# A graph attention layer on 100,000 nodes: the logits of the edge pass as a row, with the attention vector as weights

## The chip, the cores and the metric

The kernel runs on one core of a Trainium2 chip. The metric is device time in microseconds (us). The engines are named as in the profile: PE is TensorE, DVE is VectorE, ACT is ScalarE, POOL is GpSimd and SP is SyncE.

## What is computed

A graph of 100,000 nodes with 64 features each is given with 50,000 edges `src`, `dst` (sorted by `dst`) and 32 attributes of each edge. Two GATv2 layers run on `h = relu(layernorm(x))`, and `x` is added at the end:

```
def _gatv2(x, src, dst, eattr, W, b, We, att, bias, n_nodes):
    xl = x @ W + b
    m = leaky(xl[src] + xl[dst] + eattr @ We)     # max(v, 0.2 v)
    logits = m @ att
    mx = segment_max(logits, dst);  e = exp(logits - mx[dst])
    denom = segment_sum(e, dst);    alpha = e / denom[dst]
    return segment_sum(xl[src] * alpha[:, None], dst) + bias
```

Each node also has an edge to itself, whose attributes are the mean of the attributes of its incoming edges.

## The kernel before

128 partitions hold 392 edges each, in order of `dst`. A turn handles 8 edges per partition (1024 edges), so there are 49 turns (`U`), and each tile of a turn is 128 x 512 (8 edges of 64 features). The stages are: counts and index setup; a dense pass over all nodes; the **edge pass**, layer 1, which the change is about; a seam that joins segments across partitions; a backward pass of VectorE; layer 2 over the same 49 turns.

In the edge pass each engine has its own instruction stream, a loop over turns written out by hand, and the streams meet in semaphores only. Since each engine works in order, the order in `turn(k, ...)` of each engine is the schedule:

- POOL gathers the rows of the source nodes, 8 indirect DMAs a turn (line 534), into `RING`, seen as `GX` with 4 slots. Before it fills a slot again it waits for the first step of `aggregate` (line 690) of the turn that used it.
- PE: `logit_rows(k)` makes the pre-activations of the edge in `pM` (lines 1532, 1535) and of the node's own edge in `pS` (1541, 1543). `turn_rows(k+1)` transposes the gathered rows (1435), the destination rows and the edge attributes (1429). `logits(k)` (1455) multiplies each block of 128 edges, **as weights**, with a [128, 2] attention vector: for each of `pM` and `pS` four blocks, twice (relu part and linear part), 16 matmuls with 2 columns each. `z_dst(k)` (1552, 1554) makes the destination's features. The matmuls are f32, and each shows as two records.
- ACT: `leaky_rows(k)` reads `pM` and `pS` twice each, `Relu` and `Identity` (1333, 1334), since max(v, 0.2 v) = 0.8 relu(v) + 0.2 v, with the factors in `attr`. Then `exps`, and the copies of the transposed rows out of PSUM, and `norm_dst(k+2)`, 8 small activations (1353).
- DVE: `softmax_logits(k-1)` (667 to 677) first; then woven with each other `edge_attrs(k+2)` (from the copy at 1009 on), `mean1(k-2)` (`aggregate`, 690 to 717, and 1049), and `both_sides(k+1)` (1035), which adds transposed source and destination rows.
- SP loads destination rows and edge attributes three turns ahead (the latter at line 421, once the transposes of two turns earlier are done) and stores results.

## Time and profile before

| | |
|---|---|
| median of 3 runs | 2422.5 us (2415.67 to 2422.98) |
| the profiled execution: time, span | 2431.87 us, 2430.2 us |
| busy in the span: PE, DVE, ACT, POOL | 1558.8, 1449.4, 884.3, 1659.3 us |
| mean granted clock of PE | 0.753 |

The profiled execution is a single one, 9.4 us above the median, and its rows are all from that one. Busy time is a sum over stages that have different limits, so the page is read by stage below. A granted clock of 1.00 is 2.4 GHz and 0.50 is 1.2 GHz.

### The profile page before, as it was taken

The numbers are of one execution on the slowest core, as the hardware profiler recorded it, in microseconds if no ns is written. First come the engines' busy times: TensorE is split into PE (matmuls) and PEld (weight loads), VectorE is DVE, ScalarE is ACT, GpSimd is POOL, SyncE is SP. The second block draws the span as 40 slices with busy tenths as digits, with TensorE's granted clock in tenths as the row PEclk, the third lists the DMA queues.
The fourth block names the chain that finished last, engine by engine and source line by source line (L and its number), as shares of the span: only waits on it lengthen the run. The fifth ranks groups of instructions, "written<-read, shape, count | busy, mean of one in ns | idle before, by whom it ended". The sixth has DMA issues, their size and how long they took to land.

```text
span 2430.2 us, 40265 instructions
## 1 busy us (share of the span) xinstructions
PE 1558.8 (64%) x10985; PEld 1325.9 (55%) x10985; DVE 1449.4 (60%) x5367; ACT 884.3 (36%) x2170; POOL 1659.3 (68%) x1606
## 2 busy tenths in 40 slices
PE   4776576667599999999993000038654444578883
PEld 1332455555478888888882000038654444467873
DVE  7999676666546666667766555545433333346565
ACT  0000888999655554656650000012211111122221
POOL 7770577777266676777761777727777777777777
PEclk9998788888777877889885555567766666677776
DMA  6110499999744544545541444423222222233331
GB/s 209 26 24 0 160 315 313 317 315 317 265 128 132 146 140 137 151 151 153 155 149 53 130 112 121 113 87 108 74 74 75 75 74 75 62 102 105 105 102 54
DMA packets 187164, 328.30 MB, mean 135 GB/s; under 512 B 42289, under 2 KB 60497, under 8 KB 186916
## 3 DMA queue, kind: packets, MB, share of 16 engines
q1 hardware_dynamic: 136214, 264.02, 31.4%
q0 software_dynamic: 50560, 62.84, 11.6%
q8 instruction: 55, 0.90, 0.1%
q14 instruction: 65, 0.53, 0.1%
q10 hardware_dynamic: 270, 0.00, 0.0%
HBM read 155.85 MB, written 180.03 MB: 138 GB/s over the span
## 4 chain that ended last, share of the span: by engine, by line
POOL 30%; issue 23%; PE 20%; DVE 11%; DMA 7%; ACT 5%; SPq 3%; DVEq 1%; POOLq 0%
POOL out L538 17%; POOL RING L534 13%; PE pL L1455 6%; DMA out<-BIG 4%; ACT BIG L1284 4%; DVE RING L826 3%; PE pY L1552 2%; PE pW L1532 2%; DVE RING L828 2%; PE pT L1435 2%; PE pW L1535 2%; DMA BIG<-in_x 2%; DVE stats L898 1%; SPq L356 1%; PE pW L1541 1%
## 5 line engine op out<-in xcount | busy, mean ns | idle before, releaser
L534 POOL DMA_INDIRECT RING<-table,src_i x392 | 428.2, 1092 | 218.3 <-issue 111.5
L534 POOL DMA_INDIRECT RING<-in_x,dsti x392 | 399.3, 1019 | 209.5 <-issue 123.1
L538 POOL DMA_INDIRECT out<-BIG,sca_i x392 | 415.2, 1059 | 158.0 <-issue 119.2
L534 POOL DMA_INDIRECT RING<-table,zi x392 | 399.9, 1020 | 119.5 <-issue 119.5
L1624 PE MATMUL pW<-ident,RING 128*128 128x128 f32 x392 | 120.0, 405 | 532.1 <-issue 531.9
L1333 ACT ACTIVATE BIG<-pW,zb 128x512 f32<-128x512 f32 x196 | 134.8, 688 | 860.0 <-PE pW L1626 582.8
L1455 PEld LDWEIGHTS pL<-attr,BIG 128*128 128x128 f32 x3136 | 378.9, 201 | 23.0 <-issue 23.0
L1455 PE MATMUL pL<-attr,BIG 128*128 128x2 f32 x3136 | 380.7, 256 | 15.1 <-PE pW L1633 15.1
L1624 PEld LDWEIGHTS pW<-ident,RING 128*128 128x128 f32 x392 | 96.2, 302 | 534.3 <-issue 534.2
L1284 ACT ACTIVATE BIG<-BIG,nmr,rstd 128x64 f32<-128x64 f32 x784 | 265.0, 431 | 274.5 <-DVE nmd L962 274.5
L1435 PE MATMUL pT<-ident,BIG 128*64 128x128 f32 x1568 | 126.2, 311 | 127.2 <-ACT BIG L1284 127.0
L1256 DVE TENSOR_TENSOR BIG<-BIG 128x512 f32<-128x512 f32 x49 | 33.9, 692 | 273.6 <-DMA out<-BIG,sca_i 272.7
L1435 PEld LDWEIGHTS pT<-ident,BIG 128*64 128x64 f32 x1568 | 98.7, 155 | 158.7 <-ACT BIG L1284 134.9
L1471 PE MATMUL pY<-RING 128*128 128x392 bf16 x784 | 149.1, 334 | 53.5 <-DVE RING L828 53.4
L667 DVE TENSOR_TENSOR_SCAN m_all<-far,m_all,pL 128x8 f32<-128x8 f32 (+1 forms) x98 | 22.5, 230 | 265.9 <-PE pL L1455 262.7
L826 DVE TENSOR_SCALAR RING<-rcnt,den_all 128x784 bf16<-128x784 f16 x392 | 166.1, 424 | 1.2 <-PE pY L1471 1.1
L898 DVE BATCH_NORM_STATS2 stats<-BIG 128x6 f32<-128x64 f32 x784 | 101.7, 210 | 107.8 <-DMA BIG<-in_x 107.8
L1232 DVE SCALAR_TENSOR_TENSOR BIG<-BIG,notlast 128x64 f32<-128x64 f32 x391 | 111.9, 286 | 87.1 <-DVE BIG L1232 75.0
L1471 PEld LDWEIGHTS pY<-RING 128*128 128x128 bf16 x784 | 69.4, 99 | 133.1 <-DVE RING L828 91.5
L1353 ACT ACTIVATE BIG<-BIG,nmd,rsd 128x64 f32<-128x64 f32 x392 | 134.7, 432 | 11.9 <-DMA BIG<-xd_all 11.9
L1334 ACT ACTIVATE BIG<-pW,zb 128x512 f32<-128x512 f32 x196 | 133.4, 681 | 0.0
L1320 ACT ACTIVATE EX<-DX 128x32 f32<-128x32 f32 x98 | 22.4, 228 | 288.0 <-DVE DX L677 288.0
(311 smaller groups left out, 3419.3 us busy)
## 6 DMA issues: line engine op xcount, KB each, us to landing
table<-BIG SPq DMA_DIRECT2D x97, 516.0 KB
BIG<-xd_all SPq DMA_DIRECT2D x98, 256.0 KB, 3.2
st_all<-ST SPq DMA_DIRECT2D x98, 256.0 KB, 2.2
BIG<-in_x SPq DMA_DIRECT2D x97, 256.0 KB
out<-BIG SPq DMA_DIRECT2D x97, 256.0 KB
xd_all<-RING SPq DMA_DIRECT2D x49, 256.0 KB, 5.1
el_all<-EL SPq DMA_DIRECT2D x49, 256.0 KB, 3.3
table<-BIG SPq DMA_DIRECT2D x49, 256.0 KB
```

The lines of the kernel that those rows point to most:

```text
L534: pool.indirect_dma_start(out=to, out_offset=None, in_=rows_of, in_offset=bass.IndirectOffsetOnAxis(ap=index, axis=0)).then_inc(signal, 16)
L538: pool.indirect_dma_start(out=rows_of, out_offset=bass.IndirectOffsetOnAxis(ap=index, axis=0), in_=frm, in_offset=None, bounds_check=limit ...
L826: dve.tensor_scalar(OH[:, q, c, 0:2 * LO], iota_lo, lo_f[:, bass.ds(g * CG + c, 1)], None, ALU.is_equal)
L898: last = dve.bn_stats(stats[:, q, (2 + 2 * i) * T + t, :], XD[:, k % XN, t, :])
L1284: last = act.activation(TD[:, r, b, t, 0:D], XD[:, k % XN, b * T + t, :], ACT.Relu, bias=nmr[:, j % 2, c], scale=rstd[:, j % 2, c])
L1333: act.activation(mz[:, 2 * i, :], ps_i, ACT.Relu, bias=zb[:, layer:layer + 1])
L1334: act.activation(mz[:, 2 * i + 1, :], ps_i, ACT.Identity, bias=zb[:, layer:layer + 1]).then_inc(s[("mz_m", "mz_s")[i]], 1)
L1353: last = act.activation(H[:, r, t, :], XR[:, r, t, :], ACT.Relu, bias=nmd[:, c], scale=rsd[:, c])
L1435: last = pe.matmul(to[t % 2 * D:(t % 2 + 1) * D, t // 2 * P:(t // 2 + 1) * P], tile_[:, t, :], ident[:, :], start=True, stop=True)
L1455: last = pe.matmul(pL[:, c:c + 2], mz[:, 2 * i + h, j * P:(j + 1) * P], attr[:, layer, h, :], start=(h == 0), stop=(h == 1))
L1471: last = pe.matmul(pY[:, h, 0:LO], OH[:, q, c, 2 * LO:OHW], OH[:, q, c, h * LO:(h + 1) * LO], start=(isinstance(g, int) and g + c == 0), s ...
L1624: pe.matmul(pM[:, c], zs[:, c], ident[:, :], start=True, stop=False)
```

## The change

Layer 1 only; layer 2 keeps its logits. The leaky rows are made as max(v, 0.2 v): ACT writes 0.2 (v + bias) (`fifths`), DVE then takes the maximum of that and v + bias from PSUM (`leaky_max`). PE multiplies them with the attention vector as the weights (`logit_row`): two matmuls with 512 columns make `pS[0:4]`, a [4, 512] row of logits. ACT copies it to `LR` (`logit_row_out`), and PE turns it back with four matmuls against a 4x4 identity (`logits_turned`), in the turn after. The copy of the edge attributes moves from DVE to ACT, with its wait for the load, and the orders of the PE, ACT and DVE turns change.

```diff
-AT_STEPS = 4
+AT_STEPS = 3
@@ SP
-                    wait(sp, s["attr_step"], (k + 2) * AT_STEPS + 3, s["sp_went_on"])
+                    wait(sp, s["attr_step"], (k + 2) * AT_STEPS + 2, s["sp_went_on"])
-                    wait(sp, s["rows2_done"], k - 1, s["sp_went_on"])
+                    wait(sp, s["rows_s"], U + k - 1, s["sp_went_on"])
@@ DVE, setup
+            link(dve, "setup", dve.tensor_scalar(zb02[:, :], zb[:, 0:1], NEG_SLOPE, None, ALU.mult))
+            link(dve, "setup", dve.memset(atts[:, :, :], 0.0))
+            for i in range(2):
+                link(dve, "setup", dve.tensor_copy(atts[:, i, 2 * i:2 * i + 2], attp[:, 0, :]))
...
-            link(dve, "setup", dve.tensor_tensor(gmap, cum, own_z, ALU.add), s["gmap_ready"], 1)
+            link(dve, "setup", dve.tensor_tensor(gmap, cum, own_z, ALU.add))
@@ DVE, edge_attrs
-                dve.wait_ge(s[f"ea_in{r}"], dma_uses(k, r))
-                dve.tensor_copy(Va.rearrange("p f t -> p t f"), EA[:, r, :, :]).then_inc(step, 1)
-                yield
-                dve.wait_ge(step, base + 1)
+                dve.wait_ge(s["attrs_spread"], 2 * k + 1)
...
+            def leaky_max(k):
+                for i, (ps_i, made) in enumerate(((pM, "mz_m"), (pS, "mz_s"))):
+                    dve.wait_ge(s["fifths_made"], 2 * k + i + 1)
+                    if known(k, 1):
+                        dve.wait_ge(s["lrow_made"], k)
+                    dve.scalar_tensor_tensor(out=mz[:, 2 * i, :], in0=ps_i, scalar=zb[:, 0:1], in1=mz[:, 2 * i + 1, :],
+                                             op0=ALU.add, op1=ALU.max).then_inc(s[made], 1)
+                    yield
@@ DVE, turn
-                if known(k, 1) and under(k, U + 1):
-                    weave(softmax_logits(dve, k - 1, 1 - r, k - 1))
...
-                    chains.append(chain([None] * 6, both_sides(k + 1, 1 - r)))
-                weave(*chains)
+                for c in (mean, attrs, mean, leaky, mean, leaky, soft, attrs, mean, soft, mean, soft, attrs, both):
+                    next(c, None)
+                weave(mean, attrs, leaky, soft, both)
@@ ACT
+            def fifths(k):
+                for i, (ps_i, made, taken) in enumerate(((pM, "rows_m", "mz_m"), (pS, "rows_s", "mz_s"))):
+                    act.wait_ge(s[made], k + 1)
+                    if known(k, 1):
+                        act.wait_ge(s[taken], k)
+                    act.activation(mz[:, 2 * i + 1, :], ps_i, ACT.Identity, bias=zb02[:, :], scale=NEG_SLOPE
+                                   ).then_inc(s["fifths_made"], 1)
+
+            def logit_row_out(k):
+                act.wait_ge(s["lrow_made"], k + 1)
+                if known(k, 1):
+                    act.wait_ge(s["logits_ready"], k)
+                act.activation(LR[:, :], pS[0:4, :], ACT.Copy).then_inc(s["lrow_out"], 1)
+
+            def attrs_apart(k, r):
+                act.wait_ge(s[f"ea_in{r}"], dma_uses(k, r))
...
+                act.activation(V[:, D:W, :].rearrange("p f t -> p t f"), EA[:, r, :, :], ACT.Copy
+                               ).then_inc(s["attrs_spread"], 1)
                 act.activation(RM[:, D:W, 1:T],
                                same[:, bass.ds(k * T + 1, T - 1)].unsqueeze(1).to_broadcast([P, DE, T - 1]),
-                               ACT.Copy).then_inc(s["mask_spread"], 1)
+                               ACT.Copy).then_inc(s["attrs_spread"], 1)
@@ ACT, turn: the order is now
+  logit_row_out(k-1); attrs_apart(k+2); fifths(k); norm_dst(k+2); dst_rows_out(k+1); exps(k-1);
+  features_out(k+1); places(k+1)
@@ PE
+            def logit_row(k):
+                pe.wait_ge(s["mz_m"], k + 1)
+                pe.wait_ge(s["mz_s"], k + 1)
+                for i in range(2):
+                    last = pe.matmul(pS[0:4, :], atts[:, i, :], mz[:, 2 * i, :], start=(i == 0), stop=(i == 1))
+                last.then_inc(s["lrow_made"], 1)
+
+            def logits_turned(k, q):
+                pe.wait_ge(s["lrow_out"], k + 1)
...
+                for j in range(T // 2):
+                    last = pe.matmul(L[:, j, :, :], LR[:, j * P:(j + 1) * P], ident[0:4, 0:4], start=True, stop=True)
+                last.then_inc(s["logits_ready"], 1)
@@ PE, turn_rows: the transposes of the destination rows go ahead of those of the gathered rows
@@ PE, logit_rows, ahead of pS
-                    pe.wait_ge(s["mz_s"], k)
+                    pe.wait_ge(s["lrow_out"], k)
@@ PE, turn
-                if known(k, 0):
+                if known(k, 0) and under(k, U):
                     logit_rows(k, r)
+                if known(k, 1):
+                    logits_turned(k - 1, 1 - r)
+                    z_dst(k - 1, 1 - r)
                 if under(k, U - 1):
                     turn_rows(k + 1, (r4 + 1) % 4, 1 - r)
-                if known(k, 0):
-                    logits(k, r, 0)
-                    z_dst(k, r)
+                if known(k, 0) and under(k, U):
+                    logit_row(k)
@@ PE, layer 2
-                pe.wait_ge(s["rows_s"], n + 1)
-                pe.nop().then_inc(s["rows2_done"], 1)
```

## Rows read from the trace of the kernel before

**Rows 1.** The edge pass in windows: busy of each engine, PEclk, DMA, GB/s.
```profile
659.00:1306.00 647.00, 613.15 (x4165) 524.43 (x4165) 421.61 (x1207) 354.53 (x881) 430.34 (x395) 0.80 0.47 141
```

**Rows 2.** Groups of the edge pass, 676 to 1290 us.
```profile
L534 POOL DMA_INDIRECT RING<-table,src_i x379 | 415.7, 1097 | 174.4 <-issue 107.8 <-DVE den_all L691 37.0 <-DVE fin L697 27.0
...
L1455 PE MATMUL pL<-attr,BIG 128*128 128x2 f32 x1568 | 197.5, 261 | 0.0
...
L1333 ACT ACTIVATE BIG<-pW,zb 128x512 f32<-128x512 f32 x98 | 67.4, 688 | 252.0 <-PE pW L1535 227.0 <-PE pW L1543 25.0
```

**Rows 3.** Waits of POOL there: us in total, times, longest.
```profile
POOL RING L534 <- issue: 107.8, 350, 1.4
...
POOL RING L534 <- DVE den_all L691: 37.0, 18, 3.3
POOL RING L534 <- DVE fin L697: 27.0, 10, 4.2
```

**Rows 4.** PE in order of time, one turn at the upper clock: start, us, what.
```profile
1030.56 1.02 PE L1541 MATMUL pW<-hts,w1d 128*128 128x512 f32 x2
...
1032.40 1.09 PE L1435 MATMUL pT<-ident,RING 128*64 128x128 f32 x16
...
1033.92 0.38 PE L1429 MATMUL pZ<-ident,EA 128*128 128x128 f32 x2
...
1034.35 3.63 PE L1455 MATMUL pL<-attr,BIG 128*128 128x2 f32 x32
1037.85 1.14 PE L1552 MATMUL pY<-w,hts 128*128 128x128 f32 x8
...
1039.04 1.02 PE L1532 MATMUL pW<-hts,w1d 128*128 128x512 f32 x2
...
1040.79 1.02 PE L1541 MATMUL pW<-hts,w1d 128*128 128x512 f32 x2
```

**Rows 5.** PE in order of time, from logits to logits of an earlier turn.
```profile
709.46 4.83 PE L1455 MATMUL pL<-attr,BIG 128*128 128x2 f32 x32
...
722.99 4.72 PE L1455 MATMUL pL<-attr,BIG 128*128 128x2 f32 x32
```

**Rows 6.** Windows as in rows 1: two in that turn, and a longer one.
```profile
712.00:718.00 6.00, 6.00 (x22) 4.95 (x23) 3.60 (x15) 1.60 (x5) 2.87 (x4) 0.50 0.69 200
706.00:711.00 5.00, 5.00 (x49) 4.38 (x47) 3.34 (x7) 4.48 (x11) 3.91 (x4) 1.00 0.23 51
...
1111.00:1214.00 103.00, 102.69 (x757) 87.99 (x756) 74.56 (x215) 63.80 (x160) 79.69 (x74) 0.88 0.54 161
```

**Rows 7.** The dense stage: PE in order of time with the idle before, and a window (PE, PEclk).
```profile
530.43 1.09 PE L1435 MATMUL pT<-ident,BIG 128*64 128x128 f32 x16 [1.62 <-ACT BIG L1284]
...
546.70 1.09 PE L1435 MATMUL pT<-ident,BIG 128*64 128x128 f32 x16 [2.37 <-ACT BIG L1284]
...
548.00:549.00 1.00, 0.00 (x0) 0.50 1.05 400
```

**Rows 8.** DVE's first and last of a turn ahead of both_sides; SP's load of edge attributes.
```profile
1038.25 0.23 DVE L667 TENSOR_TENSOR_SCAN m_all<-far,m_all,pL 128x8 f32 x1 [2.39 <-PE pL L1455]
...
1045.48 0.69 DVE L1049 TENSOR_TENSOR BIG<-BIG 128x512 f32<-128x512 f32 x1
...
1034.75 0.35 SPq L421 DMA_DIRECT2D EA<-ea_pad  x1
```

**Rows 9.** DMA issues of the page: count, KB each, us to landing.
```profile
BIG<-xd_all SPq DMA_DIRECT2D x98, 256.0 KB, 3.2
```

**Rows 10.** Gathers of POOL, and the DVE operation beside each.
```profile
1035.58 0.94 POOL L534 DMA_INDIRECT RING<-table,src_i  x1 [0.30 <-issue]
...
1035.18 0.69 DVE L1035 TENSOR_TENSOR hts<-pT,hts 128x512 f32<-128x512 f32 x1 [0.72 <-ACT hts L1360]
...
1043.79 1.82 POOL L534 DMA_INDIRECT RING<-table,src_i  x1 [0.30 <-issue]
...
1043.74 1.10 DVE L715 TENSOR_TENSOR BIG<-ST,fin 128x512 f32<-128x512 f32 x1
```

More of the change, by code:

```diff
@@ L1054, in _ @@
             MEAN_SLOT = [0]
+            def leaky_max(k):
[6 more added lines that the diff above has]
+                    yield
             def turn(k, r4):
                 r = r4 % 2
[L1058 to L1062 removed]
+                mean, attrs, leaky, soft, both = (iter(()) for _ in range(5))
                 if known(k, 2):
                     MEAN_SLOT[0] = (r4 + 2) % 4
[L1065 removed]
+                    mean = mean1(k - 2, r)
+                if under(k, U - 2):
+                    attrs = edge_attrs(k + 2, r)
+                if known(k, 0) and under(k, U):
+                    leaky = leaky_max(k)
+                if known(k, 1) and under(k, U + 1):
+                    soft = softmax_logits(dve, k - 1, 1 - r, k - 1)
                 if known(k, -1) and under(k, U - 1):
[L1067 to L1068 removed]
+                    both = both_sides(k + 1, 1 - r)
+                for c in (mean, attrs, mean, leaky, mean, leaky, soft, attrs, mean, soft, mean, soft, attrs, both):
+                    next(c, None)
+                weave(mean, attrs, leaky, soft, both)
             def runs():
@@ L1374, in turn @@
                 r = r4 % 2
+                if known(k, 1):
+                    logit_row_out(k - 1)
                 if under(k, U - 2):
-                    mask(k + 2)
+                    attrs_apart(k + 2, r)
                 if known(k, 0) and under(k, U):
-                    leaky_rows(k, 0)
+                    fifths(k)
+                if under(k, U - 2):
+                    norm_dst(k + 2, r)
+                if known(k, -1) and under(k, U - 1):
+                    dst_rows_out(k + 1, 1 - r)
                 if known(k, 1):
@@ L1514, in turn_rows @@
             def turn_rows(k, q, r):
+                pe.wait_ge(s["hd_normed"], k + 1)
+                if known(k, 1):
+                    pe.wait_ge(s["hd_out"], k)
+                turned(pT[1], pairs(H[:, r, :, :]), s["hd_turned"])
                 pe.wait_ge(s[f"row_in{RX + q}"], dma_uses(k, q, 16 * T, 4))
@@ L1558, in turn @@
                 r = r4 % 2
-                if known(k, 0):
+                if known(k, 0) and under(k, U):
                     logit_rows(k, r)
+                if known(k, 1):
+                    logits_turned(k - 1, 1 - r)
+                    z_dst(k - 1, 1 - r)
                 if under(k, U - 1):
                     turn_rows(k + 1, (r4 + 1) % 4, 1 - r)
-                if known(k, 0):
-                    logits(k, r, 0)
-                    z_dst(k, r)
+                if known(k, 0) and under(k, U):
+                    logit_row(k)
             pe.wait_ge(s["z_out"], U)
             turns(pe, -1, 5, U - 1, turn, 4)
-            turn(U - 1, (U - 1) % 4)
+            for k in range(U - 1, U + 1):
+                turn(k, k % 4)
             def loop_logit(layer):
```

28 lines of the change are left out of this document (10 added, 18 removed).

## The prediction

> **What bounds the kernel now.** First the split by stage [rows 1]: the edge pass lies between 659 and 1306 us, and TensorE is busy for 613 of those 647 us, with a mean granted clock of 0.80. The diff changes nothing of weight in the stages before and after it. The stage before ends in transfers that open the edge pass, and the seam and layer 2 start from its end, so what the pass gains or loses moves the end of the kernel one for one.
>
> Second, the groups of the edge pass [rows 2]. There are two candidates for the bound. TensorE spends 197.5 us on the 1568 halves of the 128x2 matmuls that make the logits, which is 4.0 us of each of the 49 turns. GpSimd issues 8 gathers a turn of 1.097 us each, and 107.8 us of issue gaps over 350 of them is 0.31 us a gap, so a turn of gathers lasts 8 x 1.405 = 11.2 us if nothing stops it.
>
> Third, who stops GpSimd [rows 3]: the first steps of the mean, which free a slot of the 4-deep ring, stop it 28 times for 64.0 us. Together, (415.7 + 107.8 + 64.0) us for 379 gathers is 1.55 us a gather, 12.4 us a turn.
>
> Fourth, TensorE's turn at its two clocks. At the upper clock (2.4 GHz) [rows 4] a turn is, start to start: pM 1.75, pS 1.84, transposes 1.95, logits 3.50, z_dst 1.19 us, and from pS to pS 10.23. In the turn of [rows 5] the same work takes 722.99 - 709.46 = 13.53 us, the logits 4.83, and the clock is 1.00 from 706 to 711 us and 0.50 (1.2 GHz) from 712 to 718 [rows 6]. It fell while the logits ran: 128 weight columns are loaded for each 2 columns streamed, so this stretch asks little of the array. So the logits cost twice: 3.5 us by themselves, and about 3.3 us in the turns where the clock falls in them.
>
> TensorE alternates between 10.2 (shorter than GpSimd's 11.2) and 13.5 us (longer), and the mean lies above GpSimd's own pace. Where TensorE keeps up, GpSimd sets the pace already: 74 gathers in 103 us from 1111 on [rows 6] is 1.39 us each, 11.1 a turn.
>
> **TensorE after.** The 16 pairs of matmuls go, -3.50 us. The logit row is two f32 matmuls that stream 512 columns each, as the two halves of pM do (one of 512 and four of 128 columns), which take 1.75 us together [rows 4]: +1.75. Turning the row back is 4 matmuls of [4, 128] against a 4x4 identity; no row shows one with 4 rows of weights. The lower bound is half of L1435's pace (8 matmuls in 1.02 us, about 0.13 each), 0.5 us; the upper is the logits' own pace, 3.50/16 = 0.22 each, 0.9 us. I take 0.9, since they too load 128 columns to stream a few. Sum: 10.2 - 3.5 + 1.75 + 0.9 = 9.3 us at the upper clock.
>
> **Does the clock stay up?** The 3.5 us stretch of 2-column matmuls is gone, and what replaces it streams 512 columns at a time. What is new is a wait: TensorE now finishes ahead of GpSimd and idles about 11.2 - 9.3 = 1.9 us before the transposes of the gathered rows. In the dense stage, idle stretches of 1.62 us left the clock up, and it fell after one of 2.37 us (0.50 from 548 on) [rows 7]. So 1.9 us lies between. If it falls for one stretch like the present ones, it costs at most the same 3.3 us. A short fall of half that fits in the 1.9 us of idle time and changes nothing.
>
> The Trainium skill, "TensorE: Matmul & The Clock Gate", section on clock oscillation, says that a kernel that waits for data between bursts of matmuls drops its clock again at each wait. By that rule a TensorE that gets faster than its supplier can lose what it gained. The sum above with it is the second rival below; the trace shows both outcomes [rows 7].
>
> **VectorE after.** From L667 to the end of the mean its turn takes 1045.48 + 0.69 - 1038.25 = 7.92 us, and both_sides 0.69 more [rows 8, 10]: 8.6 us. The copy of the edge attributes moves away; I leave its saving out. Two fused ops of 128x512 that read PSUM and SBUF come in; the nearest row is L1035, same size and operands, 0.69 us. 8.6 + 1.4 = 10.0 us, under 11.2 but no longer far. That cover is thin: if it went, each 0.1 us would cost 5 us over the pass. Its order also changes: the mean goes first, which frees the ring slot earlier than now, ahead of the softmax steps; both_sides, which waits for the gathered rows, stands ahead of the last 2.5 us of the mean.
>
> **ScalarE after.** Four passes over PSUM a turn become two (0.688 us each [rows 2]), and the [4, 512] row out and the attribute copy come in, at most the same two again. So about as now, 355 us of 647 [rows 1], 7.2 us a turn: it stays well below. Two waits stand ahead of fifths. The row's copy waits for logit_row, TensorE's last work of the turn before; TensorE runs pM (1.75 us) meanwhile and needs the copy only before pS, and a copy of at most 0.69 us fits. The attribute copy waits for a load that SyncE issues when TensorE's edge transposes are done: now 1034.75, 0.8 us after they began at 1033.92 [rows 4, 8]. A load twice its size lands in 3.2 us [rows 9]. After the edge transposes TensorE has only the 1.75 us logit row left, so the load lands about 1.9 us into the next turn, the copy and mask end near 2.8, both fifths near 4.2 and both maxima near 5.7. logit_row wants them at 7.5 or later. What is queued behind on ScalarE is norm_dst and the copy of the turned dst rows; they end near 7.4, and VectorE wants the latter when the gathered rows are turned, at about 9. Price: nothing, and up to 1 us a turn if the load is late.
>
> **GpSimd after.** Its instructions don't change. Its gathers get longer beside some VectorE ops: one that began 0.05 us after L715 (two SBUF inputs) took 1.82 us, one beside L1035 (one input in PSUM) 0.94 [rows 10]. The new ops are of the latter kind, so I charge nothing; the upper bound is 0.87 us for each, 1.75 a turn.
>
> The Trainium skill, "GPSIMD Engine Reference", section Specifications, says that contention for the shared SBUF interfaces comes from VectorE instructions with two SBUF inputs or in a mode that uses both ports. By it the new ops cost GpSimd nothing and the copy that moves away was one that could; the rows above say the same of the first.
>
> **Edits costed at nothing.** The removed wait and nop of layer 2, and SyncE's wait for rows_s in their place: TensorE there idles for GpSimd every turn. The dropped gmap_ready: the table is made long before. Five more setup instructions on VectorE: at most 1 us. The drain at the end has one more TensorE turn part and one VectorE op more, while TensorE arrives less late at it: 0, between -3 and +3.
>
> **The sum.** With TensorE at 9.3 and VectorE at 10.0, GpSimd's 11.2 us is the longest. Two ways to the gain agree: its 28 stops of 64.0 us become 28 plain issue gaps of 0.31 (-55 us), or (12.4 - 11.2) x 49 = -57. I keep back 4 us for stops that stay, since VectorE at 10.0 leaves little for jitter: -52. The profiled execution took 2431.9 us (span 2430.2), 9 above the median of the runs, 2422.5. The same difference on the median gives 2370.5.
>
> **Rivals.**
> 1. Handoffs: VectorE's fixed order or the late attribute load adds 0.7 us to a turn, which then takes 11.9 to 12. For: VectorE's 10.0 us in order, across three other engines. Against: each slack above is over 1 us. -52 + 0.7 x 49 = -18, so 2405.
> 2. No gain: the clock falls in the new idle stretch as long as it does now, and TensorE's turn is 9.3 + 3.3 = 12.6 us, about the present 12.4. For: [rows 7], 2.37 us. Against: the new idle is shorter, dense work lies at both sides, and a turn that ran slow leaves no idle time in which it could fall again. 2422, between 2417 and 2432.
> 3. Slower: the two new VectorE ops hold GpSimd up as L715 does, 2 x 0.87 us a turn, so a turn takes 12.95 and the pass gains -52 + 86 = +34: 2456. It decides from 1.2 us a turn on, where the stops it removes are used up. Against: L1035's row.
> 4. Better: fewer gathers meet such an op when the order changes, and VectorE's 10.0 with GpSimd's shortest pace (0.94 + 0.30) x 8 = 9.9 sets a turn of 10.3 to 10.8: another -20 to -45, 2325 to 2350. The ops that lengthen gathers stay, so this is unlikely.
>
> **Numbers.** The forecast has 0.64 (own range 2350 to 2392), the rivals 0.15, 0.07, 0.07 and 0.07. 2370 is the likeliest. The range 2345 to 2410 takes in the first rival and the upper edge of the fourth, and leaves out 0.17. About 0.3% (7 us) is what a measurement can tell from no change. Faster: 0.64 + 0.15 + 0.07 = 0.86; same 0.06; slower 0.08.
>
> **What would show it.** Right: the matmuls L1455 gone from the edge pass, granted clock there near 1.0 instead of 0.80, TensorE idle 1 to 2 us a turn before the transposes of RING with the gather as releaser, GpSimd stopped for under 10 us in all, gathers of 1.10 us mean, a turn of 11.2 to 11.4. Wrong: mean gather above 1.2 us (rival 3), clock still near 0.8 (rival 2), or long waits of VectorE for ScalarE or of ScalarE for the attribute load (rival 1).

## The result, and the profile after

The changed kernel takes 2344.15 us (median of 4 runs, 2333.21 to 2345.16) beside 2422.74 for the kernel before (4 runs, 2415.67 to 2438.04): ratio 0.966, 95% interval 0.960 to 0.971. That is 78.6 us less, where 52 were forecast, and 0.85 us below the low end of the range. The profiled execution took 2344.75 us, its span is 2343.0. Single runs at a lower granted clock (one of e7 below, 2568.65 us, and one of the kernel before, 2448.92) are left out of all figures.

First the windows of the edge pass (columns as in [rows 1]), all of it and then its steady part between the 25th and the last gather of a source row, and the pages' slices of the granted clock, after and then before:

```profile
659.00:1223.00 564.00, 486.90 (x3137) 326.16 (x3185) 456.23 (x1256) 358.61 (x882) 411.11 (x395) 0.97 0.56 161
688.99:1185.98 496.99, 453.46 (x2947) 304.00 (x2992) 415.20 (x1142) 335.93 (x827) 384.85 (x368) 1.00 0.58 168
```

```profile
PEclk9999787888879999999975555577666666677776
PEclk9998788888777877889885555567766666677776
```

Against [rows 1] the stretch is 83 us shorter, TensorE is busy for 487 us instead of 613, and the granted clock is 0.97 instead of 0.80; in the steady part it is 1.00 (2.4 GHz). VectorE has 35 us more to do, and GpSimd's busy time fell by 19 us with the same instructions. The groups of the pass (columns as in [rows 2]):

```profile
L537 POOL DMA_INDIRECT RING<-table,src_i x379 | 396.3, 1046 | 115.5 <-issue 115.5
...
L1502 PE MATMUL pW<-BIG,atts 128*4 128x512 f32 x196 | 92.1, 592 | 0.1
L1066 DVE SCALAR_TENSOR_TENSOR BIG<-pW,zb,BIG 128x512 f32<-128x512 f32 x98 | 73.4, 749 | 27.5 <-ACT BIG L1360 27.4
L1360 ACT ACTIVATE BIG<-pW,zb 128x512 f32<-128x512 f32 x98 | 67.3, 687 | 74.9 <-PE pW L1598 52.2 <-PE pW L1590 22.4
...
L1511 PE MATMUL pL<-ident,LR 4*128 4x4 f32 x392 | 51.5, 250 | 0.7 <-ACT LR L1367 0.7
```

The line of the gathers is the result in one row. Beside [rows 2] the releasers den_all and fin are gone, and one gather lasts 1.046 us where it lasted 1.097. The waits say who waits now (engine, line, releaser: us in total, times, longest):

```profile
POOL RING L537 <- issue: 115.5, 379, 0.3
...
DVE hts L1039 <- PE pT L1473: 47.9, 38, 2.4
PE pT L1473 <- DMA RING<-table,src_i: 42.1, 46, 1.8
...
DVE BIG L1066 <- ACT BIG L1360: 27.4, 50, 1.9
...
ACT V L1376 <- DMA EA<-ea_pad: 5.5, 15, 1.5
...
PEld pL L1511 <- ACT LR L1367: 1.6, 1, 1.6
```

GpSimd issues 379 gathers with 0.30 us between any two: it is the bound of every turn. TensorE waits for the gathered rows, 0.9 us a turn. A turn of TensorE (start, us, what, idle before):

```profile
1006.77 1.88 PE L1502 MATMUL pW<-BIG,atts 128*4 128x512 f32 x4
1008.59 1.12 PE L1587 MATMUL pW<-hts,w1d 128*128 128x512 f32 x2
...
1010.44 1.02 PE L1596 MATMUL pW<-hts,w1d 128*128 128x512 f32 x2
...
1012.28 1.05 PE L1511 MATMUL pL<-ident,LR 4*128 4x4 f32 x8
1013.26 1.16 PE L1607 MATMUL pY<-w,hts 128*128 128x128 f32 x8
1014.47 0.60 PE L1467 MATMUL pT<-ident,BIG 128*128 128x128 f32 x4
1015.86 0.33 PE L1473 MATMUL pT<-ident,RING 128*64 128x128 f32 x2 [0.78 <-DMA RING<-table,src_i]
```

Logit row 1.82 us, pM 1.85, pS 1.84, turning back 0.98, z_dst 1.21, and 2.2 of transposes: 9.9 us of work. From pS to pS the 49 turns take 10.76 us in the mean and differ little (standard deviation 0.42); before they took 12.50 (1.20).

**Where the 87.2 us between the two spans went.** The first gather starts at 659 us in both (0.4 apart). From it to the end of the last gather of a source row it is 606.3 us before and 528.1 after, 78.2 less. Of these, 58.9 are stops of GpSimd that are gone (30 gaps above 0.4 us, 68.0 us in all, less the 0.3 that each keeps), and 19.3 are shorter gathers (428.2 to 408.9 us for all 392). Then the drain, until the gather of HB starts:

```profile
1185.98 1.07 POOL L537 DMA_INDIRECT RING<-table,src_i  x1 [0.30 <-issue]
...
1222.68 0.97 POOL L537 DMA_INDIRECT HB<-st_all,smi  x1 [33.13 <-DMA st_all<-ST]
```

That is 35.6 us from 1187.05 on, 40.1 before (1265.66 to 1305.77): 4.5 less. What is left of the 87.2, 4.5, lies ahead of the first gather and behind HB, in single executions of which the one before lay 9 above its median.

### The profile page after: what moved, and what is told of

It is laid out like the page before. It is cut to its first block, busy times and chain, and to the rows that moved or that the text cites. A ratio compares the mean times of both kernels' runs of the same rounds, so it can differ in the third digit from the quotient of the medians.

```text
span 2343.0 us, 38489 instructions
## 1 busy us (share of the span) xinstructions
PE 1416.5 (60%) x9908; PEld 1125.4 (48%) x10005; DVE 1483.8 (63%) x5420; ACT 887.9 (38%) x2170; POOL 1631.1 (70%) x1606
## 4 chain that ended last, share of the span: by engine, by line
POOL 44%; issue 28%; DVE 10%; DMA 8%; SPq 4%; ACT 3%; PE 2%; DVEq 1%; POOLq 0%
POOL RING L537 26%; POOL out L541 17%; DMA out<-BIG 6%; DVE RING L833 3%; ACT BIG L1302 3%; DVE RING L835 2%; SPq L359 2%; DMA BIG<-in_x 1%; DVE stats L905 1%; SPq L367 1%; DVE stats L894 1%; POOLq L541 0%; SPq L396 0%; ACT BIG L1315 0%; DVE BIG L979 0%
## 5 line engine op out<-in xcount | busy, mean ns | idle before, releaser
L537 POOL DMA_INDIRECT RING<-table,src_i x392 | 408.9, 1043 | 162.4 <-issue 119.2
L537 POOL DMA_INDIRECT RING<-table,zi x392 | 394.6, 1007 | 119.5 <-issue 119.5
L1350 ACT ACTIVATE BIG<-pW,zb 128x512 f32<-128x512 f32 x98 | 67.3, 687 | 620.5 <-PE pW L1684 594.7
L1493 PEld LDWEIGHTS pL<-attr,BIG 128*128 128x128 f32 x1568 | 179.0, 192 | 0.0
L1493 PE MATMUL pL<-attr,BIG 128*128 128x2 f32 x1568 | 178.0, 248 | 0.0
L705 DVE TENSOR_TENSOR_SCAN ST<-RM,V 128x512 f32<-128x512 f32 x98 | 119.6, 1220 | 1.8
L693 DVE TENSOR_TENSOR V<-RING,EX 128x512 f32<-128x512 f32 x98 | 107.2, 1094 | 14.7 <-ACT EX L1337 14.5
```

Source lines behind the costliest of these rows:

```text
L537: pool.indirect_dma_start(out=to, out_offset=None, in_=rows_of, in_offset=bass.IndirectOffsetOnAxis(ap=index, axis=0)).then_inc(signal, 16)
L705: dve.tensor_tensor_scan(acc.rearrange("p f t -> p (f t)"), RM[:, 0:D, :].rearrange("p f t -> p (f t)"), V[:, 0:D, :].rearrange("p f t -> ...
L1493: last = pe.matmul(pL[:, c:c + 2], mz[:, 2 * i + h, j * P:(j + 1) * P], attr[:, layer, h, :], start=(h == 0), stop=(h == 1))
```

## Experiments

Theory: the logits' 2-column matmuls made TensorE the bound, and without them GpSimd sets the turn at 8 x (gather + 0.31) us. What was not foreseen is the first factor, a gather of 1.04 and not 1.10 us. Rivals: the new order of the engines is the cause of the gain; the gathers' length follows from the kind, the total or the place of VectorE's operations. Every kernel ran beside the kernel before on the same chip (its medians 2418 to 2427 us). All figures but the first two columns are from one profile each (the mean gathers to about 0.002 us); a stop is a gap of GpSimd above 0.4 us in the pass, the clock that granted there.

| kernel | median us | ratio to before [95%] | turn us | gather us | stops: us | clock |
|---|---|---|---|---|---|---|
| before | 2422.74 | 1 | 12.50 | 1.092 | 68.0 | 0.81 |
| after | 2344.15 | 0.966 [0.960, 0.971] | 10.76 | 1.043 | 0 | 1.00 |
| e6_narrow_matmuls_added | 2577.2 | 1.066 [1.063, 1.068] | 15.53 | 1.006 | 238.4 | 0.85 |
| e4_before_half_logits | 2365.65 | 0.975 [0.971, 0.979] | 11.18 | 1.089 | 2.4 | 0.86 |
| e1_max_as_weights | 2469.56 | 1.019 [1.015, 1.023] | 13.41 | 1.073 | 116.3 | 0.77 |
| e9_weights_z_dst_later | 2362.23 | 0.976 [0.974, 0.978] | 11.24 | 1.089 | 0.4 | 0.91 |
| e10_weights_one_wide | 2367.11 | 0.977 [0.974, 0.981] | 11.12 | 1.082 | 1.8 | 0.98 |
| e3_softmax_first | 2438.86 | 1.005 [1.002, 1.008] | 12.61 | 1.042 | 101.8 | 0.95 |
| e5_copy_on_vectore | 2347.08 | 0.969 [0.966, 0.973] | 10.78 | 1.043 | 0 | 1.00 |
| e2_two_sbuf_inputs | 2346.69 | 0.967 [0.964, 0.971] | 10.85 | 1.049 | 0 | 1.00 |
| e8_vectore_shifted | 2348.35 | 0.971 [0.968, 0.973] | 10.75 | 1.037 | 0 | 1.00 |
| e7_before_new_order | 2405.30 | 0.993 [0.990, 0.995] | 12.05 | 1.031 | 68.2 | 0.87 |
| e11_half_logits_new_order | 2367.48 | 0.976 [0.974, 0.979] | 11.38 | 1.024 | 36.3 | 0.86 |
| e12_mean_ahead_of_both | 2342.38 | 0.966 [0.963, 0.968] | 10.66 | 1.027 | 0 | 0.99 |
| e13_after_product_from_psum | 2364.26 | 0.976 [0.972, 0.981] | 11.15 | 1.082 | 0 | 0.96 |
| e14_half_logits_product_from_psum | 2354.77 | 0.971 [0.966, 0.975] | 10.94 | 1.036 | 10.5 | 0.90 |
| e15_one_wide_product_from_psum | 2357.06 | 0.973 [0.969, 0.978] | 11.05 | 1.069 | 2.8 | 0.98 |
| e16_scan_delayed | 2355.45 | 0.972 [0.969, 0.975] | 10.84 | 1.053 | 0 | 1.00 |
| e17_one_wide_scan_delayed | 2355.55 | 0.971 [0.967, 0.974] | 10.96 | 1.057 | 4.0 | 0.98 |
| e18_product_from_psum_padded | 2343.05 | 0.967 [0.964, 0.970] | 10.74 | 1.036 | 0 | 1.00 |

### The 2-column matmuls

**e6**, the changed kernel with them added:

```diff
@@ logit_row, ahead of its two matmuls
+                for j in range(16):
+                    pe.matmul(pS[:, 2 * j:2 * j + 2], mz[:, 0, j % 4 * P:(j % 4 + 1) * P], attp[:, 0, :], start=True, stop=True)
```

> The changed kernel with 16 matmuls of 128x2 with 128x128 weights ahead of each logit row; their results are overwritten. Theory (2-column matmuls cost 3.5 us by themselves and pull the clock down again): TensorE's turn is 9.9 + 3.5 = 13.4 us at the upper clock and up to 16.5 where it falls; granted clock of the pass below 0.95, time 2460 to 2580. Rival (the clock fell for another reason, which is gone now): clock 1.0, a turn of 13.4, 2470.

The window of its pass, and its added matmuls (PE in order of time) in a turn at the upper clock and one in which it fell:

```profile
689.00:1400.00 711.00, 708.58 (x4388) 502.39 (x4432) 415.11 (x1136) 326.67 (x827) 373.99 (x371) 0.85 0.40 118
```

```profile
1041.23 3.63 PE L1502 MATMUL pW<-attp,BIG 128*128 128x2 f32 x32
1054.54 4.66 PE L1502 MATMUL pW<-attp,BIG 128*128 128x2 f32 x32
```

The shortest turns are 13.3 us, which is 9.9 + 3.5; the middle one is 16.55. So these matmuls cost twice, in themselves and in the clock, which goes from 1.00 to 0.85 with nothing else changed. In e6 and in the kernel before TensorE had not idled ahead of any fall of the clock, and most falls come while the 2-column matmuls run (25 of 26 and 28 of 33 between 690 and 1180 us).

**e4**, the kernel before with the linear half of layer 1's logits left out, so half of the 2-column matmuls:

```diff
-                        for h in range(2):
+                        for h in range(1 + layer):
...
-                                              start=(h == 0), stop=(h == 1))
+                                              start=(h == 0), stop=(h == layer))
```

> The kernel before, leaving out the linear half of the leaky rows in layer 1 (8 instead of 16 matmuls with 2 columns a turn). Theory (TensorE's time was the bound, and the old order of VectorE is no obstacle): TensorE's turn is 8.5 us, GpSimd sets the turn and is hardly stopped, 2345 to 2370. If gathers are 1.04 on average, their shortening comes from running unstopped; if 1.10, from the new order of VectorE. Rival (the new order of VectorE was needed): above 2390.

Fewer such matmuls alone, with the old leaky rows and the old orders, bring 0.975. This is the turn that was forecast for the change: GpSimd hardly stopped, gathers of 1.089 us, and 8 x (1.089 + 0.31) = 11.2 us, measured 11.18. The clock is still 0.86 there, and TensorE's turns last from 8.4 to 16.1 us, but they no longer stop GpSimd. What the changed kernel has beyond it is the shorter gather.

**e1**, the changed kernel with the maxima as weights (8 matmuls with 2 columns, no row to copy and turn back, z_dst in the same turn):

```diff
@@ PE, turn
-                if known(k, 1):
-                    logits_turned(k - 1, 1 - r)
-                    z_dst(k - 1, 1 - r)
...
-                    logit_row(k)
+                    logits_max(k, r)
+                    z_dst(k, r)
@@ its new logits_max, for i of pM and pS, and j of four blocks
+                        last = pe.matmul(pL[:, c:c + 2], mz[:, 2 * i, j * P:(j + 1) * P], attp[:, 0, :],
+                                          start=True, stop=True)
```

> The changed kernel, but the maxima go into TensorE as weights: 8 matmuls with 2 columns a turn, no logit row, no copy, no turning back. Theory (GpSimd's gathers set the turn, TensorE has 0.8 us to spare): TensorE's turn is shorter still, the time is that of the changed kernel, 2344 us within 6, if the clock stays up. Rival (the row form is what gains, because 2-column matmuls pull the clock down): the clock falls in part of the turns and the time is 2355 to 2400.

It is slower than before, which neither theory nor rival had. Its waits:

```profile
POOL RING L537 <- DVE den_all L694: 87.9, 30, 3.9
...
PE pY L1616 <- DVE BIG L720: 40.0, 39, 1.3
PE pL L1510 <- DVE DX L680: 38.1, 37, 1.1
```

The logits wait for the softmax steps of the turn before, which the new order of VectorE puts behind the maxima, and z_dst waits for the mean, which has moved past the end of the turn. Each is about 1 us inside TensorE's turn, and the clock is 0.77. The next run tells the two waits apart.

**e9** moves z_dst one turn on, as the changed kernel does; **e10** also puts a 512-column matmul between the two groups of four:

```diff
@@ e9, PE turn
+                if known(k, 1):
+                    z_dst(k - 1, 1 - r)
...
                     logits_max(k, r)
-                    z_dst(k, r)
@@ e10, logits_max, between its two groups
+                        pe.matmul(pS, w1d2[:, :], hts[:, q, 1, :], start=True, stop=True)
```

> As the run in which the maxima are weights, but z_dst goes one turn later, as in the changed kernel, so it no longer waits for VectorE's last op of the turn. Theory (that run was slow since TensorE waited for VectorE at z_dst and at the logits, and only then did the clock fall): TensorE's turn is about 8.3 us and a wait of 1 us, GpSimd sets the pace, 2340 to 2360. Rival (2-column matmuls pull the clock down even so): clock below 0.9; a turn of 11 us or more, 2355 to 2420.

> As the run with the maxima as weights and z_dst later, with one more matmul of 512 columns (0.86 us, its result is overwritten) between the two groups of 2-column matmuls. Theory (in that run the clock fell where 2-column matmuls and the wait for VectorE came together, so turns lasted 8.6 to 15.3 us and the gathers met VectorE's ops at every phase): the clock stays at 1.0, turns are steady, mean gather 1.05 instead of 1.089, and though TensorE does more the time goes down from 2362 to 2340 to 2352. Rival (the gathers' length has nothing to do with steady turns): gathers 1.08 or more, time 2360 or more.

With z_dst moved, 107 us of e1 come back (2362, a little above the 2340 to 2360 expected) and GpSimd sets the pace again. The logits of e9 stand behind the softmax steps as e1's do, but TensorE waits 2.5 us for them in the whole pass instead of 38. So the place of z_dst was the loss, and VectorE's new order works without the logit row too. Of the two things in which e9 still differs, uneven turns and a falling clock, e10 removes both (standard deviation 0.80 us instead of 2.30, clock 0.98), and the time stays. So steadiness of the turn alone is not what shortens the gathers. Nor is it the 2-column matmuls that lower the clock in e9: each of its 13 falls stands behind a wait of TensorE of 1.9 to 3.6 us for gathered rows, and in e10, where such waits are mostly under 1.9, there are 3.

### The moved and new operations of VectorE

**e3** puts the softmax steps first, as before. **e12** puts one more step of the mean ahead of both_sides.

```diff
@@ e3, DVE turn
-                for c in (mean, attrs, mean, leaky, mean, leaky, soft, attrs, mean, soft, mean, soft, attrs, both):
+                for c in (soft, soft, soft, mean, attrs, mean, leaky, mean, leaky, attrs, mean, mean, attrs, both):
@@ e12
+                for c in (mean, attrs, mean, leaky, mean, leaky, soft, attrs, mean, soft, mean, soft, attrs, mean, both):
```

> The changed kernel with VectorE's softmax steps first in its turn, as before the change. Theory A (the shorter gathers come from the new order of VectorE): mean gather back near 1.10, time about 2365. Theory B (they come from GpSimd no longer being stopped): gathers 1.04 while there are no stops. In both VectorE waits for the turned logits, 4.4 us into the turn, with 10 us of its own work behind it; if that makes it the bound, the turn is above 11 us.

> The changed kernel with one more step of the mean (L718, L720) ahead of both_sides, into the 1.3 us in which VectorE waits for the gathered rows. GpSimd sets the pace, so the 1.3 us are worth nothing by themselves: 2344 within 10, by how the gathers then fall (mean 1.03 to 1.07). Rival (VectorE's order is still in the bound): below 2330.

The waits of e3:

```profile
DVE m_all L670 <- PE pL L1511: 148.5, 44, 6.2
...
POOL RING L537 <- DVE den_all L694: 67.1, 30, 5.1
```

VectorE stands 3.4 us a turn for the turned logits, and with it the step that frees a ring slot: all of the gain is gone. The softmax steps behind the maxima are a condition of the change. Its gathers stay at 1.042 us, which theory A, as it was written, did not have. e12 is the lowest median of all, 1.8 us below the changed kernel, which the runs do not tell apart.

**e5** takes the attribute copy back to VectorE:

```diff
@@ edge_attrs
-                dve.wait_ge(s["attrs_spread"], 2 * k + 1)
+                dve.wait_ge(s[f"ea_in{r}"], dma_uses(k, r))
+                dve.tensor_copy(Va.rearrange("p f t -> p t f"), EA[:, r, :, :]).then_inc(s["ea_copied"], 1)
...
```

> The changed kernel with the copy of the edge attributes back on VectorE (ScalarE keeps the mask). Theory (each engine has time to spare beside GpSimd; a gather is held only if it starts beside a VectorE op with two SBUF inputs): VectorE's turn grows by 0.2 to 0.4 us to about 10.3, still under 10.76; the time is 2344 within 10, by how the gathers then fall beside VectorE's ops. Rival (VectorE's share was what the copy's move bought): above 2360.

2347.08 (2338.34 to 2349.70): this move is worth nothing that shows.

**e2** gives the new operation two SBUF inputs, **e8** adds a 128x256 copy out of PSUM (0.41 us) behind both_sides:

```diff
@@ e2, leaky_max
-                    dve.scalar_tensor_tensor(out=mz[:, 2 * i, :], in0=ps_i, scalar=zb[:, 0:1], in1=mz[:, 2 * i + 1, :],
-                                             op0=ALU.add, op1=ALU.max).then_inc(s[made], 1)
+                    dve.scalar_tensor_tensor(out=mz[:, 2 * i, :], in0=mz[:, 2 * i + 1, :], scalar=1.0 / NEG_SLOPE,
+                                             in1=mz[:, 2 * i + 1, :], op0=ALU.mult, op1=ALU.max).then_inc(s[made], 1)
@@ e8, DVE turn, after both_sides
+                dve.tensor_copy(OE[:, 0, 0:4, :], pY[:, r, 0:256].rearrange("p (t d) -> p t d", d=D))
```

> The changed kernel, but the maximum is made from max(5 u, u) of u = 0.2 v in SBUF, so both inputs of the two new VectorE ops lie in SBUF. Theory (VectorE ops with two SBUF inputs lengthen the gathers beside them): mean gather up from 1.043 to 1.10 or more, turn 10.76 to 11.2 or more, time 2365 or more. Rival (the kind of operand does not matter, only that VectorE is busy): gathers 1.04, 2344 within 6.

> The changed kernel with one more VectorE op of 128x256 from PSUM, about 0.39 us, behind both_sides; its result is not used. VectorE then works 10.4 us of a turn, still under 10.76. Theory (what lengthens a gather is where its first 0.2 us falls beside a VectorE op with two SBUF inputs, so the phase between the two engines sets GpSimd's pace): L718 starts 0.39 later and holds the gather beside it longer, mean gather 1.09 to 1.2, time 2365 to 2415. Rival (the phase does not matter, only how much such work there is): gathers 1.04, time 2344 to 2352.

In the changed kernel the 46 gathers that start beside L1066 take 0.945 us, the bare length; in e2 the 88 beside it take 0.16 more each. So the operand kind does matter for one gather. Yet the sums and the times stay (1.049 us, 2346.69), and e8's shift does nothing either. Both were puzzles at this point; the last six runs answer them.

**e7** gives the kernel before the new order of VectorE, **e11** gives it to e4:

```diff
@@ DVE, turn (both)
-                    weave(softmax_logits(dve, k - 1, 1 - r, k - 1))
...
-                weave(*chains)
+                for c in (mean, attrs, mean, attrs, mean, soft, attrs, mean, soft, mean, soft, attrs, both):
+                    next(c, None)
+                weave(mean, attrs, soft, both)
```

> The kernel before with the new order of VectorE alone. Theory (TensorE sets the pace in the kernel before, with its 16 pairs of narrow matmuls): within 10 of 2422; but TensorE's logits and z_dst wait for VectorE's softmax and mean steps, which come later in its turn now, so up to 2470 is open. Rival (the order is a large part of the gain): below 2400.

> The kernel before, leaving out the linear half of the leaky rows in layer 1, with the new order of VectorE (mean first, softmax steps behind it). Order theory (the new order of VectorE shortens the gathers): mean gather 1.04, 2335 to 2350. Theory of steady turns: the clock still falls in 8 narrow matmuls, turns stay uneven, gathers 1.08 to 1.09, 2355 to 2372.

The order alone is worth 0.993 on the old scheme, and it does shorten the gathers, from 1.09 to 1.03 and 1.02 us. But in e11 the stops took it back (25 of them, 36 us), and e9 and e10 have the new order with gathers of 1.08 to 1.09. Order is part of the cause, and not the whole.

### What sets the length of a gather

The bare gather is 0.945 us and the next starts 0.30 later. In the traces of all these kernels, where a VectorE operation with two SBUF inputs is already running as the gather starts (for 0.05 us or more), the gather ends about 0.77 us after that operation's end, if that is later than its own 0.945. This gives the length of 98.8% of 7680 gathers in the 20 traces within 0.1 us. It follows that an operation which ends less than 0.17 us behind the gather's start has no effect. One that starts after the gather has none either: 198 gathers with such a start in their first 0.17 us, and no other such operation running, took 0.947 us in the mean. A gather that starts just behind the operation's beginning is held by all of it, one that meets its end by almost nothing. Rows of one turn of the changed kernel, GpSimd's and then VectorE's:

```profile
1009.06 1.07 POOL L537 DMA_INDIRECT RING<-table,src_i  x1 [0.31 <-issue]
1010.43 0.94 POOL L537 DMA_INDIRECT RING<-table,src_i  x1 [0.30 <-issue]
1011.67 0.94 POOL L537 DMA_INDIRECT RING<-table,src_i  x1 [0.30 <-issue]
1012.92 1.07 POOL L537 DMA_INDIRECT RING<-table,src_i  x1 [0.30 <-issue]
```

```profile
1006.30 0.69 DVE L1039 TENSOR_TENSOR hts<-pT,hts 128x512 f32<-128x512 f32 x1 [1.34 <-PE pT L1473]
...
1008.61 0.69 DVE L1053 TENSOR_TENSOR BIG<-BIG 128x512 f32<-128x512 f32 x1
1009.22 1.09 DVE L693 TENSOR_TENSOR V<-RING,EX 128x512 f32<-128x512 f32 x1
...
1012.03 1.22 DVE L705 TENSOR_TENSOR_SCAN ST<-RM,V 128x512 f32<-128x512 f32 x1
```

The gather of 1009.06 is held by L1053 until 1009.30 + 0.77 = 1010.07 (seen: 1010.13), and not by L693, which starts 0.16 us behind it. That sets the three behind it in step, at 4.1, 5.4 and 6.6 us after L1039, in every turn. L705, the longest operation, runs from 5.7 to 6.9: the gather of 6.6 meets only its last 0.3 us. In e10 L705 starts at 6.4, and the same gather takes 1.71 us.

**e13, e14, e15** take one such operation away: the mean's product (L718, L715 before; 1.07 us, two SBUF inputs) reads a PSUM tile in place of the running sum (`q_psum` is set in layer 1), so layer 1's edge rows lack the summed part.

```diff
-            dve.tensor_tensor(tmpf[:, 0, :, :], acc.rearrange("p f t -> p t f"), bc(fin[:, 2, :], D),
+            dve.tensor_tensor(tmpf[:, 0, :, :], (zd if q_psum else acc.rearrange("p f t -> p t f")), bc(fin[:, 2, :], D),
```

> The changed kernel, with the mean's first product (L718, 1.07 us, two SBUF inputs) reading the PSUM tile of z_dst in place of the running sum, so that it has one SBUF input and takes some 0.68 us; the layer-1 edge rows then lack the summed part. In the changed kernel 42 gathers whose start falls into L718 are 0.33 us longer each, 13.9 us of 37.0 in all. Theory A (a gather is lengthened only by the two-SBUF operation that its start falls into, and the operations' places stay): mean gather 1.042 - 0.038 = 1.004 us, turn 8 x (1.004 + 0.31) = 10.5 us, time 2344 - 14 = 2330. Rival B (the places readjust and other operations take over the hits): mean gather 1.03 to 1.05, time 2340 to 2348. Rival C (GpSimd is no longer what sets the turn, VectorE or TensorE does): gathers shorter, but new stops of GpSimd, time unchanged.

> The kernel before with only the linear half of layer 1's logits left out (2366 us, mean gather 1.089), and the same exchange of the mean's product (there L715) for one that reads PSUM; the edge rows lack the summed part too. There 43 gathers fall near the start of L715 and are 0.67 us longer each, 28.7 us of 52.9 in all. Theory A: mean gather 1.089 - 0.08 = 1.01 us, turn 10.6, time 2366 - 28 = 2338 or less, so that the difference in gather length between this scheme and the changed kernel is gone. Rival B: mean gather stays 1.07 to 1.10 and time 2360 to 2370. Between: other operations take a part of the hits, 1.04 to 1.06 and 2345 to 2358.

> The changed kernel with the maxima as weights, z_dst one turn later and one wide matmul between (2367 us, mean gather 1.082), with the same exchange of the product. There the long hits are on the scan L705 (43 gathers, 0.70 us each, 30.2 us of 50.6) and only 5.0 us on the product. Theory A: mean gather falls by 0.015 only, to 1.067, time 2362. Rival B (the total time in which VectorE reads two SBUF inputs sets the mean, whichever operation it is): the same fall as in the other two kernels of this call, 0.03 to 0.05, and time 2352.

e14 fell by 0.053 us a gather and 11 us, about half of what theory A gave; e15 by 0.013, as it gave. Their times alone decide little (ratios 0.971 beside e4's 0.975 and 0.973 beside e10's 0.977, intervals that overlap). e13 went against both: with VectorE's work cut by 0.4 us a turn and a two-input operation gone, gathers went from 1.043 to 1.082 and the kernel lost 20 us. Its rows, GpSimd and then VectorE:

```profile
1006.58 1.56 POOL L537 DMA_INDIRECT RING<-table,src_i  x1 [0.30 <-issue]
1008.44 0.94 POOL L537 DMA_INDIRECT RING<-table,src_i  x1 [0.30 <-issue]
1009.69 1.84 POOL L537 DMA_INDIRECT RING<-table,src_i  x1 [0.30 <-issue]
```

```profile
1003.84 0.69 DVE L1039 TENSOR_TENSOR hts<-pT,hts 128x512 f32<-128x512 f32 x1 [0.83 <-PE pT L1473]
1005.76 0.69 DVE L1053 TENSOR_TENSOR BIG<-BIG 128x512 f32<-128x512 f32 x1
1006.37 1.08 DVE L693 TENSOR_TENSOR V<-RING,EX 128x512 f32<-128x512 f32 x1
1009.56 1.21 DVE L705 TENSOR_TENSOR_SCAN ST<-RM,V 128x512 f32<-128x512 f32 x1
```

L693 now meets a gather, and the two behind it come 0.5 us later than in the changed kernel, so that one starts 0.13 us after L705 does and pays for all of it. In e13 the clock falls too, in a stretch without any 2-column matmul. TensorE's wait for the rows behind these long gathers, and its clock ahead of and behind 1014.57 (window: us, PE busy, PEclk, DMA, GB/s):

```profile
1014.57 1.94 PE L1473 MATMUL pT<-ident,RING 128*64 128x128 f32 x16 [1.96 <-DMA RING<-table,src_i]
1012.00:1014.50 2.50, 0.60 (x4) 1.00 0.24 53
1014.70:1018.00 3.30, 3.30 (x21) 0.50 0.25 60
```

That makes its turns uneven (standard deviation 1.40 us) and moves L1039, but GpSimd is never stopped, so the time is lost in the gathers' lengths. Neither the share of an operation nor the total sets the mean; what is left is the place. So three kernels add work to VectorE, each at a place chosen from these rows: **e16** ahead of L705 in the changed kernel, **e17** the same with 512 columns in e10, **e18** behind the product in e13.

```diff
@@ e16, ahead of the scan (e17: 8 in place of 4)
+            if l1:
+                dve.tensor_copy(OE[:, 0, 0:4, :], zd[:, 0:4, :])
@@ e18, ahead of the mean's second product
+            if l1:
+                dve.tensor_copy(OE[:, 0, 0:4, :], zd[:, 0:4, :])
```

> The changed kernel with one more VectorE operation a turn, a 128x256 copy out of PSUM (0.41 us, it moves what follows by 0.33) directly ahead of the scan L705; the result is the same. Theory A (places): in the changed kernel the gathers of a turn start at 4.12, 5.37 and 6.62 us after L1039, in step with the end of L1053, and L705 lasts from 5.72 to 6.94, so that the gather of 6.62 meets only its end and takes 1.07 us. With L705 from 6.05 to 7.27 that gather is held until 7.27 + 0.77: 1.42 us, the next starts 0.33 later, and the turn is 0.33 longer: mean gather 1.083, turn 11.1, time 2344 + 16 = 2360 (2355 to 2364), though the same copy at another place cost nothing (2348). Rival B (work of VectorE does not matter, its total with two SBUF inputs does): mean 1.04, time 2343 to 2350.

> The changed kernel with the maxima as weights, z_dst one turn later and one wide matmul between (2367 us, mean gather 1.082), with one more VectorE operation, a 128x512 copy out of PSUM (0.68 us, it moves what follows by 0.60) directly ahead of the scan L705. Theory A: here L705 lasts from 6.36 to 7.58 us after L1039 and the gather of 6.62 is held by nearly all of it (1.71 us). From 6.96 on, it comes after that gather has got through (0.94), and the next one, at 7.87, meets only its end (1.08): the added work makes the kernel faster. VectorE then ends its turn near 10.8, so turn 10.8 to 10.9, mean gather 1.05, time 2367 - 14 = 2353 (2345 to 2359). Rival B: nothing gets shorter by more work: mean 1.08, time 2366 to 2380.

> The kernel with the mean's product read from PSUM (2364 us, mean gather 1.082, 20 us more than the changed kernel though an operation with two SBUF inputs had gone), with a 128x256 copy out of PSUM (0.41 us) behind that product, which puts the operations after it nearly where the changed kernel has them; the edge rows lack the summed part. Theory A: without the copy L1053 ends at 2.61 us after L1039 and L693 (2.53 to 3.61) is met by a gather that then ends at 4.3, the next two at 5.5 and 6.8, so that one starts at 5.9 and is held by the whole of L705 (1.6 to 1.84 us). With the copy, L1053 ends at 2.94, L693 is passed, and L705 is met at its end: mean gather 1.03, turn 10.7, time 2342 (2335 to 2349), about 22 us faster by more work. Rival B: mean 1.08, time 2362 to 2372.

e16's rows, GpSimd and then VectorE:

```profile
1008.16 1.40 POOL L537 DMA_INDIRECT RING<-table,src_i  x1 [0.30 <-issue]
1009.86 1.14 POOL L537 DMA_INDIRECT RING<-table,src_i  x1 [0.31 <-issue]
```

```profile
1001.53 0.69 DVE L1041 TENSOR_TENSOR hts<-pT,hts 128x512 f32<-128x512 f32 x1 [0.96 <-PE pT L1475]
...
1007.26 0.41 DVE L706 COPY BIG<-pY 128x256 f32<-128x256 f32 x1
1007.59 1.21 DVE L707 TENSOR_TENSOR_SCAN ST<-RM,V 128x512 f32<-128x512 f32 x1
```

All three went the way of the places. In e16 the gather at 6.63 takes 1.40 us (1.42 forecast), and that is what it shows: its time, 2355.5 (2353.6 to 2358.9; 2360 forecast), has a ratio of 0.972 whose interval overlaps with those of the changed kernel and of e8. Part is given back, since the next turn's product then holds its gather 0.14 us and not 0.33. e17 does more work than e10 and is 11.6 us faster (ratio 0.971 for 0.977, intervals that just touch). e18 does more than e13 and is 21 us faster (0.967 for 0.976, intervals apart by 0.002), 2343 where 2342 was forecast. The rule explains the puzzles too: in e8 the shift ends where L1066 waits for ScalarE, 5.05 us after L1039, so L705 stays at 5.72; in e2 L1066 holds the gather of 5.4 (1.19 us), and the next then starts too late to meet L705.

## Why the prediction was right, and where it missed

- **The bound and its cause.** Right. TensorE was the bound because the 2-column matmuls took 3.5 us and pulled the clock down (e6, e4). After, GpSimd is.
- **TensorE after, 9.3 us.** Measured 9.9: logit row 1.82 (1.75), turning back 0.98 (0.9), transposes 0.26 more than in [rows 4], pM 0.1 more. It had no price, since TensorE waits 0.9 us a turn all the same.
- **The clock.** Right for this kernel: 1.00, and rival 2 did not come. The idle stretches before the transposes are 0.9 us in the mean and 1.8 at the longest, all under the 2.37 of [rows 7], and no fall stands behind any. But the 1.9 us of the sum would have been near it: in e13, 11 of the 14 waits above 1.85 us (the longest 2.07) have a fall behind them. What kept the waits short here is that TensorE's work came out 0.6 us longer and the turn 0.4 shorter than forecast, which is luck. The Trainium skill's section on clock oscillation ("TensorE: Matmul & The Clock Gate") tells of a kernel whose clock falls again at each wait for data; its waits are longer than this kernel's. e13's trace agrees at 11 of 14, the changed kernel's shows none.
- **VectorE after, 10.0 us.** Measured 9.0: a turn of 10.8 less 1.84 of waits ((47.9 + 11.1 + 27.4) / 47). The new operation takes 0.749 us, not 0.69. More room than forecast, and the 4 us that were kept back for stops were not needed: all stops went.
- **ScalarE and the handoffs.** Right. The attribute copy (0.67 us) waits 5.5 us in all for its load, the turning back waits once; rival 1 did not come. e1 and e3 show how near it was in other orders: 1 to 3 us a turn.
- **The new operations charge GpSimd nothing.** Right, by the trace and by e2's contrast; rival 3 did not come. The Trainium skill ("GPSIMD Engine Reference", Specifications) names two SBUF inputs as what contends, and in these traces only such operations held a gather. The prediction took the copy that moved away for one that could; in e5, where it is back on VectorE, 44 gathers that start while it runs take 0.943 us, so this copy held none.
- **The step that failed: "8 x 1.405 = 11.2".** The gather's 1.097 us was taken over from the old schedule as if it belonged to the gather. It is 0.945 plus what its start happens to meet, and the change moves VectorE's operations against it. With 1.043 the turn is 10.8, 19.3 us less over the pass. Two smaller terms come on top. The stops were worth 58.9 us where 52 were charged (4 kept back, and two stops, of 2.5 and 1.4 us, that the sum had not counted), and the drain gave 4.5 (forecast between -3 and +3). That is 30.7 in the two profiles; the medians missed by 26.6. It is rival 4, which the prediction put at 0.07 with a turn of 10.3 to 10.8. Its against, "the ops that lengthen gathers stay", counted operations; e13 shows that their count is not what matters. That doubt was worth more than 0.07: in the schedules measured here that GpSimd paces, the mean ran from 1.027 to 1.089, which is 24 us over 392 gathers.

**What stays open.** What fixes VectorE's places is partly a chain of other waits (L1066 for ScalarE, L1039 for the landed rows), so the mean gather of a new order was not computed ahead of a run, except by small edits to one with known places. The 0.05 and 0.77 us are fits to the traces, not measured stages. The rows of e13 leave open how much of its uneven turns comes from the clock and how much from the gathers, as each moves the other. Why the drain is 4.5 us shorter was not tried.

## What to carry to other kernels

Put the operand with few columns on the weights' side and stream the long one: at the upper clock that took 0.7 us a turn off TensorE (3.50 to 1.82 + 0.98), and a clock that no longer fell took off more (the turn before was 12.50 us in the mean and 10.23 at the upper clock). Halving the number of narrow matmuls was enough as well to make GpSimd the bound (e4, e9). When the bound moves to an engine that shares something with another, don't price it with a duration from the old schedule: take the undisturbed one (0.945) and the longest that was seen as the two ends. Where GpSimd's gathers are the bound, line up VectorE's two-input operations with them: each gather that starts just behind such an operation's beginning costs up to 0.9 us, one at its end 0.1, and added work of the one-input kind can be a way to move it (e17, e18).

## What the hardware showed that was not expected

- A gather is held only by a VectorE operation with two SBUF inputs that is already running when it starts, and then until 0.77 us after that operation's end. The mean of the 8 gathers of a turn was 1.03 to 1.09 us by the places of these operations, and 0.41 us more work a turn made a kernel 21 us faster (e18).
- Four transposing matmuls of a [4, 128] block, f32, take 0.98 us, 0.25 each: no less than for 128 rows with two columns (0.22).
- The clock fell in two ways. A busy TensorE lost it in 16 matmuls with 2 columns in a row, with no idle ahead (0.85 in e6, 0.81 before). And it fell behind waits for gathered rows of about 2 us and more: in e13 behind 11 of the 14 above 1.85 us, in e4 behind 14 of 19, in e9 all 13 falls. None of the waits of the changed kernel, up to 1.8 us, was followed by one.
